# A transformer block on eight cores: engine orders from tables of positions, masks broadcast from SBUF, and x2's low part read from PSUM

## The chip, the cores and the metric

One Trainium2 chip, all 8 cores. Each core takes one sequence of the batch (512 tokens, 128 features) and computes the whole block for it; the cores exchange nothing. The metric is the device time in microseconds of the slowest core.

## The reference, cut to what matters

```
x = x + attn(layernorm(x))           # attn(z) = causal_attention(layernorm(z)*ln_w + ln_b) @ wo + z
x = x + ffn(layernorm(x))

attn:  16 heads of width 8, causal softmax(q k^T / sqrt(8)) v
ffn:   gate = x @ W_gate                                  # 8 experts
       mask = softmax(gate where gate >= second largest)  # 0 for the other six
       h    = relu(x @ W1[e] + b1[e])                     # 512 hidden values, every expert
       y    = h @ W2[e] + b2[e]
       out  = mean over e of (y * mask[e])
```

All eight experts are computed for all tokens, and `mask` weighs them.

## The kernel before, in words

**Parts of the work.** The tokens are worked on in two halves of 256. The attention has 8 stages (half, group of four heads); for each stage and head TensorE computes scores for the maxima (step MX, L1032), VectorE reduces them (L844), TensorE computes the transposed scores (ST, L1057), ScalarE takes exponentials (EX, L719), GpSimd masks them (PM, L638), and TensorE multiplies by the values (PV, L1074). NMT, Q2, OC, NT, AT, WO, X1, XN2, X2T and X2L are the small steps between: the negated maxima (NMT) and their copy (Q2), the copy of the values' sum (OC), its normalising (NT), the output product (WO), the second layer norm (X1 on VectorE L871 to L882 and on GpSimd L648, XN2), its transpose (X2T) and the split of x2 into a high and a low part (`x2_hi` by ScalarE, X2L L894 by VectorE: `x2_lo = x2_t - x2_hi`). KP, QP, KS and QS make keys and queries; KP and QP split them in the same way (L819 is the subtraction, with one operand in PSUM). SyncE copies the keys of most groups from SBUF to SBUF (L561), 32 partitions of 1 KB in each DMA.

**The experts.** The first layer is cut into 56 chunks of 128 hidden values (tokens: one half for experts 0 to 4 and 7, all 512 for experts 5 and 6). For chunk n TensorE does L1 n (L1125 to L1127), ScalarE or VectorE writes the hidden value twice, rounded and full (HID n; L757 and L761, or L932 and L936), GpSimd or VectorE takes the difference, the low part (HL n, L537), and TensorE does L2 n (L1143 to L1146) into one of two sum banks. After four chunks VectorE combines the sum with the expert's mask (CB m; L951 multiplies, L955 adds); CB 0 to 4 are experts 0 to 4 of the first half, CB 5 to 9 the same of the second half. L2 of sum m+2 waits for CB m, because it takes its bank. The first layer runs ahead of the second by ten chunks (LAG), in four PSUM banks, each free when HID has read it.

**The masks.** VectorE makes `m_tok` from the gates (GT, GE), TensorE transposes it (MKT, L1108), ScalarE copies it to `m_t` (8 partitions, one for each expert, L749). SyncE then stores `m_t` to a DRAM tensor `masks` (L575), waits for that, and broadcasts the rows over 128 partitions with two DMAs a half (L583): experts 0 and 1 into `junk`, 2 to 7 into the later part of `p`, which must be free of the attention first.

**The weights.** SyncE loads the expert weights in eight pieces of 512 KB into two buffers `w_raw` (L567, L569); each waits until GpSimd has made the low parts (W, L644) of the piece before the last. ScalarE (L731) or VectorE (L852) casts the high parts; step W n is one half of a piece.

**What sets the order.** Every engine runs its steps in order and waits on semaphores. The orders are lists made by four functions (`tensor_plan` L170, `scalar_plan` L200, `vector_plan` L223, `pool_plan` L248) that go slot by slot (a slot is a stage and a head, 32 in all) and then chunk by chunk, and place the other steps by small dictionaries (`TENSOR_AT`, `TENSOR_BY` and so on). PSUM banks are given out in the order of TensorE's list; `work_read` says which semaphore frees the bank of a step. The lines that matter for the combines:

```
dve.wait_ge(l2_done, C * n + C)
for half in range(first // HALF, (first + tokens) // HALF):
    dve.wait_ge(masks_loaded[half][0 if e < 2 else 1], 16)
```

Of the kernel before, what the change touches and what calls it, by code (L numbers as in the profile page):

```python
# [106 lines left out]
TENSOR_AT = {("QS", 2): (0, 0), ("KS", 3): (0, 1), ("KP", 1): (0, 2), ("VP", 0): (0, 3), ("QP", 1): (0, 3), ("QS", 3): (1, 0),  # L110
# [28 lines left out]
POOL_BY = {("X1", 1): 8}

W_HEADS = [(0, 0), (1, 2), (2, 3), (3, 0), (3, 3), (4, 0), (4, 1), (4, 3), (5, 1), (5, 2), (6, 0), (6, 3)]
W_CHUNKS = [19, 26, 28, 35]
W_ON = ["vector", "vector", "scalar", "scalar", "scalar", "vector", "scalar", "vector", "scalar", "vector", "scalar", "vector",
        "scalar", "scalar", "scalar", "scalar"]


def placed(table, at):

    return [(step[0],) + SPREADS[step[1]] if step[0] in ("KS", "QS") else step for step in table if table[step] == at]


# [17 lines left out]

def tensor_plan():  # L170

    plan = [("WARM", WARM), ("YT", 0), ("WARM", FILLER), ("KP", 0), ("QP", 0), ("WARM", FILLER)]
# [2 lines left out]
    for t, h, scores in slots():
        late = t // G
        before = (t - 1) // G
        parts = [("PV", t - 1, b) for b, at in enumerate(PV_AT[before]) if at == h] if t > 0 else []
        if h == NMT_AT[late] and t < LAST:
            plan.append(("NMT", t + 1))  # L180
        if h == NT_AT[late] and t > 1:
            plan.append(("NT", t - 2))
        if (t, h) == (0, 1):
            plan.append(("YT", 1))
        first = scores[:1] + [("ST", t, h, 0)] if MX_FIRST[late] and t + h > 0 else [("ST", t, h, 0)] + scores[:1]
        plan += first + parts[:1] + scores[1:]
        if late:
            plan.append(("ST", t, h, 1))
        plan += parts[1:] + placed(TENSOR_AT, (t, h))
# [8 lines left out]


def scalar_plan():  # L200

# [20 lines left out]

def vector_plan():  # L223
# [4 lines left out]
    for t, h, scores in slots():  # L228
        plan += scores
        if h == NTV_AT[t // G] and t > 1:  # L230
            plan.append(("NT", t - 2))
        plan += split(W_HEADS, 0, (t, h), "vector") + placed(VECTOR_AT, (t, h))
    plan += [("HL", n) for n in range(FILL - 1) if LO_ON[n] == "vector"] + [("NT", LAST - 1)]
    for n in range(FILL, NCH + LAG + 2):
        plan += placed(VECTOR_BY, n)
        plan += split(W_CHUNKS, len(W_HEADS), n, "vector")
        if n < NCH and HID_ON[n] == "vector":
            plan.append(("HID", n))
        if 0 <= n - 1 < NCH and LO_ON[n - 1] == "vector":
            plan.append(("HL", n - 1))  # L240
        done = n - LAG - 1
        if done >= 0 and done % C == C - 1:
            plan.append(("CB", done // C))
# [51 lines left out]
def moe_block_kernel(nc, x, ln_w, ln_b, wqkv, wo, w_gate, w1, b1, w2, b2, out):  # L295
# [891 lines left out]
```

## Time and profile before

| what | value |
|---|---|
| time, median of 3 runs (lowest to highest) | 125.39 us (125.23 to 125.95) |
| the profiled execution, its own time | 125.36 us |
| its span (slowest core, from first to last instruction) | 123.6 us |
| spans of cores 0 to 7 | 122.4, 123.6, 120.2, 123.3, 123.6, 122.9, 120.5, 123.2 us |
| busy: TensorE, VectorE, ScalarE, GpSimd | 110.0, 99.4, 79.0, 89.8 us |
| moved by DMA | 8.07 MB |

Times are in microseconds from the start of the span unless marked ns. PE is TensorE's matmuls and PEld its weight loads, DVE is VectorE, ACT ScalarE, POOL GpSimd, SPq the queue of SyncE that issues DMAs. L12 is line 12 of the kernel. TensorE's matmuls are pipelined and their ends modelled, so a full PE row is not a PE at its peak. The attention lasts to about 66 us, with the first expert chunks in its last stage; the experts fill the rest.

### The profile page before, as it was taken

The numbers are of one execution on the slowest core, as the hardware profiler recorded it, in microseconds if no ns is written. First come the engines' busy times: TensorE is split into PE (matmuls) and PEld (weight loads), VectorE is DVE, ScalarE is ACT, GpSimd is POOL, SyncE is SP. The second block draws the span as 40 slices with busy tenths as digits, with TensorE's granted clock in tenths as the row PEclk, the third lists the DMA queues.
The fourth block names the chain that finished last, engine by engine and source line by source line (L and its number), as shares of the span: only waits on it lengthen the run. The fifth ranks groups of instructions, "written<-read, shape, count | busy, mean of one in ns | idle before, by whom it ended". The sixth has DMA issues, their size and how long they took to land.

```text
span 123.6 us, 2762 instructions; the slowest of 8 cores (120.2 to 123.6 us)
## 1 busy us (share of the span) xinstructions
PE 110.0 (89%) x847; PEld 91.7 (74%) x847; DVE 99.4 (80%) x299; ACT 79.0 (64%) x186; POOL 89.8 (73%) x115
## 2 busy tenths in 40 slices
PE   4879989999999699999799999889798499999971
PEld 4767779886877457756667889689797488988860
DVE  5596979777999487796887768999991699899981
ACT  2215658866967877687575577795799368976200
POOL 7399939788878566648426825979999599999800
PEclk9999999999999999999999999999999999999998
DMA  2530010134643516150150257000019900000002
GB/s 85 134 129 0 11 35 11 48 102 131 200 123 100 156 38 152 27 166 0 23 152 3 34 104 185 22 0 3 11 33 63 229 14 0 0 5 0 0 0 85
DMA packets 10429, 8.07 MB, mean 65 GB/s; under 512 B 1144, under 2 KB 9392, under 8 KB 10416
## 3 DMA queue, kind: packets, MB, share of 16 engines
q1 hardware_dynamic: 9984, 7.71, 25.3%
q10 hardware_dynamic: 432, 0.20, 0.6%
q8 instruction: 7, 0.11, 0.4%
q14 instruction: 6, 0.05, 0.2%
HBM read 6.84 MB, written 0.28 MB: 58 GB/s over the span
## 4 chain that ended last, share of the span: by engine, by line
PE 65%; DVE 10%; DMA 8%; issue 7%; ACT 6%; SPq 2%; POOL 1%; ACTq 0%
PE pv_ps L1074 8%; PE shared L1032 7%; PE st_ps L1057 6%; PE shared L1125 5%; DMA w_raw<-in_w_dram 5%; PE shared L1127 4%; PE shared L1126 4%; PE pv_ps L1143 3%; PE pv_ps L1146 3%; DMA early<-in_x_dram 3%; PE pv_ps L1144 3%; PE st_ps L1146 2%; PE st_ps L1144 2%; PE st_ps L1143 2%; PE shared L971 2%
## 5 line engine op out<-in xcount | busy, mean ns | idle before, releaser
L844 DVE CUSTOM_DVE_ANT_0 junk<-shared,mask 128x128 f32<-128x128 f32 (+1 forms) x64 | 28.8, 488 | 6.9 <-PE shared L1032 5.1
L719 ACT ACTIVATE p<-st_ps 128x384 f32<-128x384 f32 (+1 forms) x48 | 24.4, 528 | 6.7 <-PE st_ps L1057 6.4
L638 POOL TENSOR_SCALAR_AFFINE_SELECT p<-p 128x256 f32<-128x256 f32 x32 | 13.4, 428 | 12.7 <-ACT p L719 12.6
L644 POOL TENSOR_TENSOR w_lo<-w_raw,w_hi 128x512 fp32r<-128x512 f32 x16 | 20.7, 1295 | 1.8 <-ACT w_hi L731 1.4
L1032 PE MATMUL shared<-kz,q 128*128 128x128 f32 (+1 forms) x64 | 20.4, 369 | 0.7 <-DVE qn L844 0.5
L1057 PE MATMUL st_ps<-q,kz 128*128 128x256 f32 x96 | 19.1, 281 | 0.0
L1057 PEld LDWEIGHTS st_ps<-q,kz 128*128 128x128 f32 x96 | 15.7, 189 | 3.2 <-ACT p L719 1.2
L537 POOL TENSOR_TENSOR kz<-p,kz 128x256 fp32r<-128x256 f32 (+1 forms) x15 | 14.7, 995 | 2.8 <-DVE p L936 2.8
L1125 PE MATMUL shared<-x,w_lo 128*128 128x256 f32 (+1 forms) x44 | 14.0, 318 | 2.1 <-DVE p L936 1.5
L1032 PEld LDWEIGHTS shared<-kz,q 128*128 128x128 f32 x64 | 10.6, 189 | 5.2 <-issue 3.9
L757 ACT ACTIVATE kz<-shared,b_t 128x256 fp32r<-128x256 f32 (+1 forms) x17 | 8.6, 503 | 8.8 <-PE shared L1127 8.8
L1074 PE MATMUL pv_ps<-p,v_op 128*32 128x256 f32 (+1 forms) x192 | 13.0, 354 | 0.4 <-ACT o_sb L726 0.4
L1127 PE MATMUL shared<-x,w_hi 128*128 128x256 f32 (+1 forms) x44 | 13.0, 295 | 0.0
L1126 PE MATMUL shared<-x,w_hi 128*128 128x256 f32 (+1 forms) x44 | 13.0, 294 | 0.0
L537 POOL TENSOR_TENSOR kq<-p,q 128x256 fp32r<-128x256 f32 (+1 forms) x12 | 11.2, 954 | 1.7 <-DVE p L936 1.7
L537 POOL TENSOR_TENSOR kz<-early,kz 128x256 fp32r<-128x256 f32 x15 | 12.3, 841 | 0.0
L1125 PEld LDWEIGHTS shared<-x,w_lo 128*128 128x128 f32 x44 | 8.3, 188 | 3.6 <-DVE p L936 2.3
L955 DVE TENSOR_TENSOR attn<-attn,o_sb 128x256 f32<-128x256 f32 (+1 forms) x12 | 8.7, 727 | 0.4
L761 ACT ACTIVATE p<-shared,b_t 128x256 f32<-128x256 f32 (+1 forms) x17 | 9.0, 531 | 0.0
L1126 PEld LDWEIGHTS shared<-x,w_hi 128*128 128x128 f32 x44 | 8.3, 189 | 0.2
L982 PE MATMUL st_ps<-ident 128*128 128x128 f32 x34 | 7.0, 377 | 1.6 <-POOL ident L598 1.6
L1127 PEld LDWEIGHTS shared<-x,w_hi 128*128 128x128 f32 x44 | 8.3, 188 | 0.2
(143 smaller groups left out, 303.3 us busy)
## 6 DMA issues: line engine op xcount, KB each, us to landing
w_raw<-in_w_dram SPq DMA_DIRECT2D x8, 512.0 KB, 4.5
p<-masks SPq DMA_DIRECT2D x2, 768.0 KB, 9.1
kz<-x SPq DMA_DIRECT2D x24, 32.0 KB, 1.9
junk<-masks SPq DMA_DIRECT2D x2, 256.0 KB, 6.5
early<-in_x_dram SPq DMA_DIRECT2D x2, 128.0 KB, 3.2
out_dram<-xr SPq DMA_DIRECT2D x2, 128.0 KB, 1.9
wqkv_s<-in_wqkv_dram ACTq DMA_DIRECT2D x1, 192.0 KB, 3.1
wo_s<-in_wo_dram SPq DMA_DIRECT2D x1, 64.0 KB, 3.4
```

The costliest lines, as they stand in the source:

```text
L537: engine.tensor_tensor(h_lo[n % RING][:, 0:tokens], hr[n % RING][:, 0:tokens], h_hi[n % RING][:, 0:tokens].bitcast(F32), ALU.subtract).the ...
L638: g.affine_select(out=v, in_=v, compare_op=ALU.is_ge, fill=0.0, base=0, pattern=[[0, 2], [1, P]], channel_multiplier=-1).then_inc(p_masked, 1)
L644: g.tensor_tensor(w_lo[:, n, part], w_raw[:, at % WRAW, part], w_hi[:, n, part].bitcast(F32), ALU.subtract).then_inc(w_lo_ready, 1)
L719: a.activation(p[:, s % 2, h, 4 * u:4 * u + w // P, :].rearrange("p b q -> p (b q)"), st_ps[:, n % 2, 0:w], ACT.Exp, scale=scale).then_inc ...
L761: a.activation(hr[n % RING][:, 0:tokens], l1_banks[L1_BANK[n]][:, 0:tokens], ACT.Relu, bias=b_t[:, e * C + c:e * C + c + 1]).then_inc(hidd ...
L844: last = v.tensor_tensor_reduce(out=junk[:, n % 2, at:at + w], in0=bank_of(step)[:, at:at + w], in1=mask[:, S - w:S], op0=ALU.add, op1=ALU ...
L1032: last = t.matmul(bank_of(step)[:, at:at + w], q1[:, g, i * P:(i + 1) * P], kz[:, g, h, 0:w], start=True, stop=True)
L1057: last = t.matmul(st_ps[:, n % 2, at:at + tiles * P], kz[:, g, h, j * P:(j + 1) * P], q2[:, s % 2, first:first + tiles * P], start=True, s ...
L1074: last = t.matmul(pv_ps[R * h:R * h + R, s % 2, first:first + tiles * P], v_op[:, j, HG * g + h, :], p[:, s % 2, h, 4 * u + at // P:4 * u ...
L1125: t.matmul(bank, w1_of(w_lo, e, c), x2_hi[:, cols], start=True, stop=False)
L1126: t.matmul(bank, w1_of(w_hi, e, c), x2_lo[:, cols], start=False, stop=False)
L1127: t.matmul(bank, w1_of(w_hi, e, c), x2_hi[:, cols], start=False, stop=True).then_inc(l1_filled, 1)
```

## The change

1. The four lists are made by rules that give each step a position (a number), and a table for each engine (`TENSOR_MOVED`, `SCALAR_MOVED`, `VECTOR_MOVED`, `POOL_MOVED`) that gives some steps another one; the list is sorted by position. The steps are the same, on the same engines. What comes out in another order, among others: on TensorE second-layer chunks stand in runs of one to four (L2 31 to 34 after L1 41, say, where `L2 n` and `L1 n+10` took turns), first-layer chunks likewise, and products with the values (PV) in pairs; on VectorE HID 23, 27 and 31 stand ahead of HL 21, 25 and 29, GT 1 ahead of CB 1, GE 1 behind CB 2, CB 6 to 9 one or more places later, XN2 1 ahead of CB 0; on ScalarE MKT 0 behind OC 7 (it was ahead of HID 6), MKT 1 ahead of HID 25 (it was behind HID 26 and W 13), W 6 behind QS 7, EX 4.2.0 and EX 4.2.1; on GpSimd X1 (1) behind HL 8, 10, 11 and 12.
2. The DRAM tensor is gone. For each half SyncE issues eight DMAs, each from one partition of `m_t` to 128 partitions of one mask, each with a semaphore of its own, and a combine waits for its expert's.
3. X2L reads the PSUM bank of X2T in place of `x2_t`, and the bank is free when X2L is done (it was when ScalarE had copied it). `x2_t` is still written, for the gates.

```diff
+def order(rules, moved):
+
+    placed = [(moved.get(step, at), n, step) for n, (at, step) in enumerate(rules)]
+    return [step for _, _, step in sorted(placed)]
...
+TENSOR_MOVED = {('KP', 0): -0.97,
...
+    ('L2', 30): 61.4125,
+    ('L1', 38): 61.475,
+    ('L1', 39): 62.35,
+    ('L1', 41): 64.275,
+    ('L2', 31): 64.3875,
+    ('L2', 33): 64.75,
+    ('L2', 34): 65.1875,
...
+SCALAR_MOVED = {('KS', 2, 0, 256): -0.9475,
...
+    ('QS', 3, 256, 256): 18.5063,
+    ('EX', 4, 2, 1): 18.5125,
+    ('W', 6): 18.525,
...
+    ('MKT', 0): 38.114,
...
+    ('MKT', 1): 56.9449,
+    ('HID', 26): 57.2125,
...
+VECTOR_MOVED = {('MX', 0, 0, 0): -0.9225,
...
+    ('GT', 1): 49.3219,
+    ('CB', 1): 49.9625,
...
+    ('HL', 21): 57.925,
+    ('HL', 25): 59.925,
...
+    ('CB', 6): 72.6,
+    ('CB', 7): 75.05,
+    ('CB', 8): 80.6,
...
+POOL_MOVED = {('MASK',): -0.995,
...
+    ('X1', 1): 45.4195,
...
+    for n in range(NCH):
+        rules.append((SLOTS + n + 0.5, ("L2", n)))
+        if n + LAG + 1 < NCH:
+            rules.append((SLOTS + n + 0.6, ("L1", n + LAG + 1)))
...
+    return order(rules, TENSOR_MOVED)
...
-    masks = nc.dram_tensor("masks", [E, S], F32, kind="Internal").ap()
...
-        masks_stored = sem("masks_stored")
-        masks_loaded = [[sem(f"masks_loaded{half}{part}") for part in range(2)] for half in range(2)]
+        masks_loaded = [[sem(f"masks_loaded{half}{e}") for e in range(E)] for half in range(2)]
...
-                "X2T": (x2_t_ready, n + 1),
+                "X2T": (x2_lo_ready, n + 1),
...
                 sp.wait_ge(m_t_ready, half + 1)
-                sp.dma_start(masks[:, cols], m_t[:, cols]).then_inc(masks_stored, 16)
-                sp.wait_ge(masks_stored, 16 * (half + 1))
-                for part, (first, to) in enumerate(((0, junk), (2, later_masks))):
-                    if half == 0 and part == 1:
+                for e in range(E):
+                    if half == 0 and e == 2:
 
                         sp.wait_ge(o_copied, LAST + 1)
-                    count = 2 if part == 0 else E - 2
-                    source = masks[first:first + count, cols].rearrange("(a e) s -> a e s", a=1).broadcast_to([P, count, HALF])
-                    sp.dma_start(to[:, :, cols], source).then_inc(masks_loaded[half][part], 16)
+                    sp.dma_start(mb[e][:, cols], m_t[e:e + 1, cols].rearrange("a (b s) -> a b s", b=1).broadcast_to([1, P, HALF])).then_inc(masks_loaded[half][e], 16)
...
-                    v.tensor_tensor(x2_lo[:, cols], x2_t[:, cols], x2_hi[:, cols].bitcast(F32), ALU.subtract).then_inc(x2_lo_ready, 1)
+                    v.tensor_tensor(x2_lo[:, cols], bank_of(("X2T", half))[:, 0:HALF], x2_hi[:, cols].bitcast(F32),
+                                    ALU.subtract).then_inc(x2_lo_ready, 1)
...
-                        dve.wait_ge(masks_loaded[half][0 if e < 2 else 1], 16)
+                        dve.wait_ge(masks_loaded[half][e], 16)
```

## Rows read from the trace of the kernel before

**Rows 1.** The cores: span and mean granted TensorE clock of each.

```profile
core 2: 120.2 us, clock 0.986
...
core 4: 123.6 us, clock 0.997
```

**Rows 2.** Windows of 10 us: busy time (instructions) by engine, clock, DMA share, GB/s.

```profile
80.00:90.00 10.00, 8.81 (x74) 8.36 (x73) 9.72 (x25) 7.67 (x21) 8.74 (x10) 1.00 0.02 4
90.00:100.00 10.00, 7.97 (x62) 7.42 (x62) 6.39 (x13) 6.88 (x18) 8.58 (x11) 1.00 0.69 105
100.00:110.00 10.00, 10.00 (x63) 8.94 (x62) 9.47 (x15) 8.77 (x17) 10.00 (x9) 1.00 0.01 2
```

**Rows 3.** Waits, core 4: who waited for whom, us in total, times, longest.

```profile
DVE attn L951 <- issue: 3.5, 1, 3.5
...
PE pv_ps L1143 <- DVE attn L951: 2.0, 1, 2.0
...
PE shared L1125 <- DVE p L936: 1.5, 3, 0.7
...
PE shared L1041 <- ACT q L704: 1.0, 1, 1.0
```

**Rows 4.** Timeline of VectorE: start, duration, line, operation, idle before and releaser.

```profile
75.45 0.48 DVE L951 SCALAR_TENSOR_TENSOR attn<-st_ps,b_t,junk 128x256 f32<-128x256 f32 x1
...
92.83 0.47 DVE L936 TENSOR_SCALAR p<-shared,b_t 128x256 f32<-128x256 f32 x1
96.84 0.48 DVE L951 SCALAR_TENSOR_TENSOR attn<-pv_ps,b_t,junk 128x256 f32<-128x256 f32 x1 [3.54 <-issue]
...
98.36 0.48 DVE L951 SCALAR_TENSOR_TENSOR o_sb<-st_ps,b_t,junk 128x256 f32<-128x256 f32 x1
```

**Rows 5.** Timelines of ScalarE and of SyncE's queue around the masks.

```profile
69.29 0.39 ACT L726 ACTIVATE o_sb<-pv_ps 128x256 f32<-128x256 f32 x1 [0.84 <-PE pv_ps L1074]
...
87.80 0.36 ACT L749 ACTIVATE m_t<-shared 8x256 f32<-8x256 f32 x1
...
88.18 0.29 SPq L575 DMA_DIRECT2D masks<-m_t  x1
89.49 0.36 SPq L583 DMA_DIRECT2D junk<-masks  x1
```

**Rows 6.** DMA, 85 to 100 us (two rows), then 15 to 20 us: us to landing last.

```profile
p<-masks SPq DMA_DIRECT2D x1, 768.0 KB, 9.8
junk<-masks SPq DMA_DIRECT2D x1, 256.0 KB, 7.3
...
DMA packets 193, 0.14 MB, mean 28 GB/s; under 512 B 64, under 2 KB 192, under 8 KB 192
...
q1 hardware_dynamic: 192, 0.13, 10.1%
...
kz<-x SPq DMA_DIRECT2D x4, 32.0 KB, 1.8
```

**Rows 7.** Waits of TensorE on core 2, which has none for L951.

```profile
PE shared L1041 <- ACT q L704: 0.3, 1, 0.3
```

**Rows 8.** Timelines of SyncE's queue and of ScalarE around the cast W 6.

```profile
34.57 0.58 SPq L569 DMA_DIRECT2D w_raw<-in_w_dram  x1
...
40.72 0.63 ACT L731 ACTIVATE w_hi<-w_raw 128x512 fp32r<-128x512 f32 x1 [1.45 <-DMA w_raw<-in_w_dram]
```

**Rows 9.** Timeline of GpSimd: the two longest idle times of the expert stage.

```profile
75.60 0.70 POOL L648 TENSOR_TENSOR rs<-rs_in,half_neg 128x2 f32<-128x2 f32 x1 [2.73 <-DVE rs_in L882]
...
98.52 0.74 POOL L537 TENSOR_TENSOR kq<-p,q 128x256 fp32r<-128x256 f32 x1 [1.42 <-DVE p L936]
```

**Rows 10.** Groups of instructions by line and form: busy us, mean ns, idle before.

```profile
L894 DVE TENSOR_TENSOR x<-x_t,x 128x256 fp32r<-128x256 f32 x2 | 1.9, 962 | 1.4 <-ACT x_t L740 1.4
...
L819 DVE TENSOR_TENSOR kq<-shared,kq 128x256 fp32r<-128x256 f32 x4 | 1.7, 425 | 1.3 <-ACT kq L681 1.2
```

**Rows 11.** Timeline of VectorE: the last combine.

```profile
119.39 0.48 DVE L951 SCALAR_TENSOR_TENSOR o_sb<-pv_ps,b_t,p 128x256 f32<-128x256 f32 x1 [0.27 <-PE pv_ps L1146]
```

More of the change, by code:

```diff
@@ L139 @@
[L139 to L149, printed above, removed]
 def direct(step):
@@ L162, in by_heads, with mx_slots @@
     return plan
-def split(places, first, at, engine):
-    return [("W", first + n) for n, place in enumerate(places) if place == at and W_ON[first + n] == engine]
+def order(rules, moved):
+    placed = [(moved.get(step, at), n, step) for n, (at, step) in enumerate(rules)]
+    return [step for _, _, step in sorted(placed)]
+MX_AHEAD = [1, 1, 1, 1, 1, 1, 0, 2, 1, 1, 1, 1, 1, 1, 1, 1, 1, 1, 1, 1, 1, 1, 1, 1, 1, 1]
+SLOTS = HG * len(STAGES)
+def mx_slots():
+    at, m = {}, HG + LEAD
+    for slot, heads in enumerate(MX_AHEAD):
+        for n, later in enumerate(range(m, m + heads)):
+            at.update({step: slot + 0.02 * n for step in mx(later)})
+        m += heads
+    return at
@@ new lines @@
+SCALAR_MOVED = {('KS', 2, 0, 256): -0.9475,
+    ('QS', 1, 0, 256): -0.9469,
+    ('KS', 1, 0, 256): -0.9463,
+    ('QS', 2, 0, 256): -0.5494,
+    ('YT', 1): 0.1475,
+    ('KP', 1): 1.7,
+    ('EX', 0, 3, 0): 2.75,
+    ('Q2', 1): 3.0,
+    ('QP', 1): 4.0812,
+    ('KS', 0, 256, 256): 4.55,
+    ('EX', 1, 1, 0): 4.575,
+    ('QS', 3, 0, 256): 4.6,
+    ('KS', 1, 256, 256): 8.3204,
+    ('QS', 0, 256, 256): 8.3321,
+    ('EX', 1, 2, 0): 8.3438,
+    ('OC', 0): 8.3594,
+    ('EX', 1, 3, 0): 8.375,
+    ('Q2', 2): 9.234,
+    ('EX', 2, 0, 0): 9.5204,
+    ('EX', 2, 1, 0): 9.8469,
+    ('OC', 1): 9.9285,
+    ('EX', 2, 2, 0): 10.0101,
+    ('EX', 2, 3, 0): 10.4117,
+    ('W', 2): 11.275,
+    ('EX', 3, 0, 0): 12.65,
+    ('QS', 1, 256, 256): 12.6817,
+    ('QS', 2, 256, 256): 12.6818,
+    ('W', 3): 12.6819,
+    ('EX', 3, 1, 0): 15.2955,
+    ('EX', 3, 2, 0): 15.4396,
+    ('Q2', 4): 15.7278,
+    ('W', 4): 15.7847,
+    ('EX', 3, 3, 0): 15.799,
+    ('EX', 4, 0, 0): 15.8026,
+    ('B1T',): 15.8061,
+    ('OC', 2): 15.8132,
+    ('KS', 3, 256, 256): 16.2928,
+    ('EX', 4, 0, 1): 16.7723,
+    ('EX', 4, 1, 0): 17.5375,
+    ('QS', 3, 256, 256): 18.5063,
+    ('EX', 4, 2, 1): 18.5125,
+    ('W', 6): 18.525,
+    ('Q2', 5): 20.1806,
+    ('EX', 4, 3, 1): 20.1912,
+    ('OC', 3): 20.2019,
+    ('EX', 5, 0, 0): 20.7947,
+    ('EX', 5, 0, 1): 21.3875,
+    ('EX', 5, 1, 0): 21.4156,
+    ('EX', 5, 1, 1): 21.914,
+    ('EX', 5, 2, 0): 21.9718,
+    ('EX', 5, 2, 1): 22.0297,
+    ('Q2', 6): 22.3148,
+    ('W', 8): 22.3859,
+    ('EX', 5, 3, 0): 22.6,
+    ('EX', 5, 3, 1): 23.7837,
+    ('OC', 4): 23.8422,
+    ('AT', 0): 23.8617,
+    ('EX', 6, 0, 0): 24.625,
+    ('EX', 6, 0, 1): 24.65,
+    ('EX', 6, 1, 0): 24.675,
+    ('Q2', 7): 27.525,
+    ('EX', 6, 3, 0): 27.5375,
+    ('X2T', 0): 27.5438,
+    ('OC', 5): 27.975,
+    ('EX', 7, 0, 0): 28.05,
+    ('EX', 7, 0, 1): 28.75,
+    ('EX', 7, 1, 0): 29.5375,
+    ('EX', 7, 2, 0): 29.7875,
+    ('EX', 7, 2, 1): 29.9062,
+    ('GE', 0): 30.7265,
+    ('EX', 7, 3, 0): 31.5469,
+    ('OC', 6): 31.5485,
+    ('HID', 6): 32.005,
+    ('OC', 7): 36.078,
+    ('MKT', 0): 38.114,
+    ('HID', 10): 42.125,
+    ('AT', 1): 42.3312,
+    ('W', 12): 43.1375,
+    ('X2T', 1): 48.25,
+    ('HID', 16): 48.4375,
+    ('HID', 17): 48.625,
+    ('GE', 1): 49.3875,
+    ('HID', 20): 50.3125,
+    ('HID', 21): 53.8625,
+    ('MKT', 1): 56.9449,
+    ('HID', 26): 57.2125,
+    ('HID', 28): 57.2437,
+    ('W', 13): 62.1812,
+    ('HID', 30): 63.2125,
+    ('W', 14): 66.075,
+    ('HID', 36): 67.4,
+    ('HID', 38): 69.4,
+    ('W', 15): 73.65,
+    ('HID', 54): 85.65}
@@ new lines @@
+VECTOR_MOVED = {('MX', 0, 0, 0): -0.9225,
+    ('KS', 1, 0, 256): -0.905,
+    ('W', 0): -0.8688,
+    ('MX', 1, 0, 0): -0.8675,
+    ('MX', 1, 1, 0): -0.5528,
+    ('MX', 1, 2, 0): 2.0312,
+    ('MX', 1, 3, 0): 2.1375,
+    ('VP', 0): 2.2438,
+    ('KP', 1): 2.35,
+    ('MX', 2, 1, 0): 2.95,
+    ('QP', 1): 4.1312,
+    ('MX', 2, 2, 0): 5.275,
+    ('MX', 2, 3, 0): 5.8468,
+    ('W', 1): 6.4187,
+    ('MX', 3, 0, 0): 7.7555,
+    ('MX', 3, 1, 0): 8.0,
+    ('MX', 3, 2, 0): 8.2069,
+    ('MX', 3, 3, 0): 8.8659,
+    ('VP', 1): 9.8609,
+    ('NT', 0): 9.8681,
+    ('MX', 4, 0, 0): 9.9729,
+    ('MX', 4, 1, 1): 12.08,
+    ('MX', 4, 3, 0): 13.15,
+    ('MX', 4, 3, 1): 14.38,
+    ('MX', 5, 0, 1): 15.4637,
+    ('W', 5): 15.9058,
+    ('MX', 5, 1, 1): 16.3117,
+    ('NT', 1): 16.5025,
+    ('MX', 5, 3, 0): 16.9134,
+    ('NT', 2): 17.2336,
+    ('MX', 5, 3, 1): 17.5538,
+    ('MX', 6, 0, 0): 17.7922,
+    ('MX', 6, 1, 0): 19.4937,
+    ('MX', 6, 2, 0): 19.5538,
+    ('MX', 6, 2, 1): 21.0012,
+    ('W', 7): 21.2506,
+    ('MX', 6, 3, 0): 21.8229,
+    ('MX', 6, 3, 1): 22.3953,
+    ('W', 9): 22.5025,
+    ('MX', 7, 1, 0): 22.6422,
+    ('NT', 3): 23.3174,
+    ('MX', 7, 1, 1): 23.6238,
+    ('X1', 0, 0): 25.041,
+    ('MX', 7, 2, 1): 25.0739,
+    ('X1', 0, 1): 25.1069,
+    ('MX', 7, 3, 0): 25.1234,
+    ('X1', 0, 2): 25.1399,
+    ('X1', 0, 3): 25.5025,
+    ('NT', 4): 27.925,
+    ('HID', 0): 28.425,
+    ('HID', 1): 28.9656,
+    ('GT', 0): 29.1473,
+    ('HID', 2): 29.6925,
+    ('W', 11): 31.8757,
+    ('NT', 5): 34.0589,
+    ('HID', 3): 34.2223,
+    ('GE', 0): 34.7125,
+    ('HID', 4): 34.7377,
+    ('HID', 5): 34.763,
+    ('HL', 1): 36.1711,
+    ('NT', 6): 37.5609,
+    ('HL', 5): 38.9506,
+    ('HID', 7): 40.6625,
+    ('NT', 7): 41.05,
+    ('X1', 1, 2): 45.3195,
+    ('X1', 1, 3): 45.3428,
+    ('HL', 9): 45.3661,
+    ('HL', 13): 45.3894,
+    ('XN2', 1): 45.4825,
+    ('CB', 0): 46.48,
+    ('HID', 15): 47.4775,
+    ('GT', 1): 49.3219,
+    ('CB', 1): 49.9625,
+    ('HL', 17): 50.1063,
+    ('HID', 19): 50.25,
+    ('CB', 2): 50.9625,
+    ('GE', 1): 55.3312,
+    ('HID', 27): 57.8125,
+    ('HL', 21): 57.925,
+    ('HL', 25): 59.925,
+    ('HID', 31): 61.8125,
+    ('CB', 5): 62.2032,
+    ('HL', 29): 62.5938,
+    ('HL', 33): 68.5,
+    ('HID', 35): 69.0,
+    ('HL', 37): 69.5,
+    ('HID', 39): 71.05,
+    ('CB', 6): 72.6,
+    ('CB', 7): 75.05,
+    ('CB', 8): 80.6,
+    ('HL', 49): 83.0593,
+    ('CB', 9): 83.9827,
+    ('HID', 51): 84.9062,
+    ('CB', 10): 86.7531,
+    ('HID', 55): 87.6765,
+    ('HL', 53): 88.6,
+    ('OT', 1): 144.5}
@@ new lines @@
+POOL_MOVED = {('MASK',): -0.995,
+    ('W', 0): -0.865,
+    ('XR', 0): -0.1825,
+    ('PM', 0, 1): 2.4844,
+    ('PM', 1, 0): 3.75,
+    ('PM', 1, 1): 4.1875,
+    ('W', 1): 8.0,
+    ('PM', 1, 3): 8.25,
+    ('PM', 2, 1): 8.875,
+    ('XR', 1): 9.0,
+    ('PM', 2, 3): 10.75,
+    ('W', 2): 11.0,
+    ('W', 3): 13.3,
+    ('PM', 3, 0): 13.4,
+    ('PM', 3, 2): 14.95,
+    ('PM', 3, 3): 14.9875,
+    ('W', 4): 15.025,
+    ('W', 5): 15.0625,
+    ('PM', 4, 0): 16.64,
+    ('W', 6): 19.0,
+    ('PM', 4, 2): 19.25,
+    ('W', 7): 19.9262,
+    ('PM', 5, 0): 20.9381,
+    ('PM', 5, 1): 21.95,
+    ('PM', 5, 2): 22.2,
+    ('W', 8): 23.593,
+    ('PM', 6, 0): 23.6859,
+    ('X1', 0): 24.9,
+    ('PM', 6, 1): 25.7,
+    ('W', 9): 27.7858,
+    ('W', 10): 28.4062,
+    ('PM', 6, 3): 28.4531,
+    ('HL', 0): 29.375,
+    ('PM', 7, 0): 29.8125,
+    ('PM', 7, 1): 30.25,
+    ('W', 11): 33.5807,
+    ('PM', 7, 3): 35.0,
+    ('HL', 2): 35.25,
+    ('X1', 1): 45.4195,
+    ('HL', 20): 51.625,
+    ('HL', 27): 59.25,
+    ('HL', 28): 62.0,
+    ('W', 13): 62.25,
+    ('HL', 34): 67.25,
+    ('HL', 35): 67.625,
+    ('W', 14): 69.125,
+    ('HL', 38): 69.75,
+    ('W', 15): 73.5,
+    ('HL', 55): 87.0}
@@ L174, in tensor_plan @@
     plan += [("WARM", 4), ("NMT", 0)] + [step for m in range(HG, HG + LEAD) for step in mx(m)]
[L175 to L189, printed above, removed]
@@ L227, in vector_plan @@
     plan += [step for m in range(HG, HG + LEAD) for step in mx(m)]
[L228 to L243, printed above, removed]
```

360 lines of the change are left out of this document (295 added, 65 removed), and 4 rows, old and new, of the table TENSOR_AT.

## The prediction, made before the changed kernel was run

> **What bounds the kernel now.** I read first the spans of the cores, because the time is that of the slowest core. The reader should see that the cores run the same program at nearly the same clock, and yet core 2 ends at 120.2 us and core 4 at 123.6 [rows 1]; core 6 ends at 120.5 (table above). Something takes 3.1 to 3.4 us on one core and not on another. The sum below is made against the profiled execution: 125.36 us, of which 123.6 are the span and 1.8 lie around it. The median of the runs shown is 125.39, so the same.
>
> Next the windows of the second half [rows 2]. TensorE is busy 8.81 of 10 us, then 7.97, then 10.00. Where it is full it is the bound. GpSimd is as full from 100 us on (10.00 of 10), and VectorE nearly (9.47). So this stage is tight on three engines, and a gain for one is only a gain if the other two can follow.
>
> Then the list of waits [rows 3]. VectorE stands 3.5 us once ahead of a combine (L951), released by no engine ("issue"), and TensorE stands 2.0 us behind that combine. TensorE waits 1.5 us in three waits for VectorE's hidden values (L936), and 1.0 us once for ScalarE's q1 copy (L704).
>
> The timeline of VectorE places the first [rows 4]: a hidden chunk begins at 92.83, and the next work is the combine at 96.84 which reads `junk`. That is CB 5, expert 0 of the second half. What it lacked is a mask. ScalarE wrote `m_t` at 87.80; SyncE stored it to DRAM at 88.18, waited for the store, and issued the broadcasts at 89.49 [rows 5]. That one took 7.3 us to land [rows 6], so 96.8: the same moment. Core 2 has no such wait of TensorE at all, and 0.3 us instead of 1.0 for L704 [rows 7]. This explains the 3.3 us between the cores: DMA whose speed differs from core to core.
>
> The wait for L704 is a DMA too [rows 8]. SyncE issued a weight load at 34.57. ScalarE stood 1.45 us for that load, from 39.3 until its cast W 6 began at 40.72; the q1 copy QS 7 is queued behind that cast.
>
> **The change, part by part.** *Masks.* Removed: for each half the store to DRAM, the wait for it and two broadcasts. Added: eight DMAs for each half, each of which reads one row of `m_t` in SBUF and writes 128 KB. SyncE's issues go from 6 to 16, at 0.36 us each (the row at 89.49) some 3 us of a queue that has nothing else to do until the output: nothing. The store and its wait, 1.31 us (88.18 to 89.49), go. What one such DMA takes is not in the trace. From below: the SBUF-to-SBUF copies of K, 32 KB, land in 1.8 us [rows 6]. The nearest row for size and destination is the DRAM broadcast of the second half: 1 MB, the last of it landed 9.8 us after its issue, so 1.2 us for 128 KB. I take 2.5 us for the first mask and 1.2 for each later one. From above see the rival with a serial source. With `m_t` at about 88.2 or earlier, the first mask lands at 91, and CB 5 wants it at 93.2. The combines after it are 1.5 us apart or more (96.84 and 98.36 are the closest), so all others are in time. Gain: TensorE's 2.0 us. The first half's MKT moves behind OC 7 on ScalarE, which ended at 69.7; the first combine ran at 75.5 [rows 4], and a mask sent at 70 lands at 72.5, so nothing.
>
> Is there room for these 2.0 us? GpSimd stood 1.42 us in the same stretch, and before that 2.73 us for the layer norm's power [rows 9]. The table puts X1 (1) behind the low parts 8, 10, 11 and 12, four operations of 0.7 us or so, whose inputs are ready. They fill the 2.7 us, and the power itself comes where it came before. So GpSimd can give 4 us, and I count the 2.0 in full, with nothing of its own for this move.
>
> *The cast W 6* moves behind QS 7 and two exponentials. Gain: TensorE's 1.0 us [rows 3]. Where the stall goes: the exponentials of stage 4, head 3 now stand behind the cast, when the load has landed anyway (40.7). The loads themselves are gated by the casts and by GpSimd's low parts, of which some are one place later; I charge nothing, with 1.0 us as the other end.
>
> *x2's low part* (X2L) reads the PSUM bank instead of `x2_t`. The form with two SBUF inputs takes 962 ns; the same subtraction with one input in PSUM (L819) takes 425 [rows 10]. That is 0.54 us, twice. The bank is held until X2L has read it, some 0.5 us longer; its next holders (NT 5, MKT 1) come 2 us later, so nothing. The first chunk of each half waits for X2L, but TensorE has second-layer work beside the second one. I take 0.5, with ends 0 and 1.1.
>
> *HID ahead of HL, combines later, second-layer chunks in runs.* TensorE's 1.5 us for L936 are waits for a bank of the first layer, freed by VectorE's hidden values, which stand behind low parts and combines. In the table HID 23, 27 and 31 stand ahead of HL 21, 25 and 29. Ends: 0 and 1.5. I take 0.7, since VectorE itself is busy 9.72 of 10 us from 80 to 90 and can reorder but not shed.
>
> *The rest of the tables* (scores and values of the attention in pairs, NMT and NT earlier or later by a place or two): no wait above 0.5 us answers to it. I take 0.3, between a loss of 1.5 and a gain of 1.5.
>
> Sum: 2.0 + 1.0 + 0.5 + 0.7 + 0.3 = 4.5 us. 125.36 - 4.5 = 120.9 us. As a test: the first two, 3.0 us, are what cores 2 and 6 already lack, and they end 3.1 to 3.4 us earlier.
>
> **Rivals.** *Only the DMA waits go.* The tables' other moves balance out. Then every core is like core 2: 125.36 less 3.3 is 122.0 us. For it: the stage is tight on three engines, and a new order sheds no work.
>
> *GpSimd becomes the bound.* Second-layer chunks in runs shorten the lead of the first layer (at L2 34 it is 7 chunks, where it was 10), and each needs GpSimd's low part. If GpSimd gains only the 1.42 us that it stood, the time is 125.36 - 1.4 = 124.0. Against it stand the 2.7 us ahead of X1 (1).
>
> *One source row is read one packet at a time (slower).* All 128 packets of a mask read the same partition, and all eight rows lie in partitions 0 to 7. The copies of K, which run beside each other from 32 partitions, kept the engines busy for 10.1% of 16 x 5 us, 8.1 us for 192 packets, 64 of them small [rows 6]: 42 to 63 ns for 1 KB. If the packets of a mask follow each other, a mask takes 128 x 42 ns = 5.4 us. Sixteen from 70 us on end at 156. The last combine needs the last one; from there to the end of the span it is 4.2 us [rows 11], and 1.8 around it: 162 us. It decides from about 3 us a mask: only then are the first half's masks not through by 88 and the second half's first not there at 93. For it: no row reads one partition so often. Against it: the broadcast from DRAM read the same bytes 128 times too and moved 1 MB in 9.8 us.
> The Trainium skill has a rule that says so (SBUF — State Buffer, "Door 1: The DMA port swizzle"): DMA reaches each group of eight partitions through one port, and four partitions gave 27.6 GB/s; an estimate by that page is 4.8 us a mask and a time of some 152 us, and no row here shows it.
>
> *The runs starve the banks (slower).* Three first-layer chunks in a row take TensorE 3 x 0.35 us, and each needs a bank that ScalarE or VectorE frees in about 0.8 us. Half a microsecond of wait at some ten such runs is 5 us: 125.36 - 3.3 + 5 = 127.
>
> *The tables give it all back:* 3.3 us gained and 3 lost in smaller waits, 125.1.
>
> **How the numbers follow.** The forecast's own case 0.53, only the DMA waits 0.20, GpSimd bound 0.06, given back 0.05, serial source 0.12, starved banks 0.04. Predicted: 120.9 us. The low end takes every gain at its upper bound: 2.0 + 1.0 + 1.1 + 1.5 + 1.5 = 7.1, so 118.3. The high end takes in the cases up to 125.1 and what a run scatters, 125.5. Outside lie the two slower cases and a small part below. By 0.5%, about what a measurement of this kernel can tell from no change (0.6 us), faster is 0.53 + 0.20 + 0.06 = 0.79, the same 0.05, slower 0.16.
>
> **What would show it.** Right: no wait of VectorE for a mask in L951 (before 3.5 us); the spans of the eight cores within 1.5 us of each other; mask DMAs that land in 2 to 4 us; L1041 without its 1.0 us; X2L at about 0.43 us; GpSimd without 2.7 us of idle ahead of L648. Wrong: mask DMAs landing 5 us apart, with VectorE standing at every combine from CB 5 on; or TensorE's waits for L936 longer than 1.5 us in sum; or GpSimd full from 76 us to its last low part, with TensorE waiting for it in L1146.

## The result and the profile after

The changed kernel takes 147.6 us (147.4 to 147.9), the kernel before 125.5 in the same runs: ratio 1.174, 95% interval 1.168 to 1.180. It is slower by 22 us where 120.9 was forecast. The profiled execution has a span of 145.6 us, and now all eight cores end within 1.2 us of each other (144.4 to 145.6). The prediction named such closeness as a sign of being right; here it means that every core stands for the same masks (15.7 to 16.6 us once, on each).

The list of waits of the changed kernel (us in total, times, longest) answers to [rows 3]:

```profile
ACT kz L1194 <- PE shared L1565: 21.1, 8, 16.4
DVE attn L1389 <- issue: 16.5, 1, 16.5
POOL kq L978 <- DVE p L1374: 16.3, 1, 16.3
...
PE pv_ps L1581 <- DVE attn L1389: 14.7, 1, 14.7
...
DVE o_sb L1389 <- issue: 6.1, 3, 3.1
```

The wait that the change was to remove, 3.5 us ahead of the combine of the second half's expert 0, has become 16.5 us, and every engine stands behind it once for as long: TensorE 14.7, ScalarE and GpSimd 16.4 and 16.3. The chain that ended last is 37% "SPq L1020" and 11% "DMA p<-m_t", that is the mask DMAs: from 67.36 us, when the first of them is issued, to 138.66 it holds them and, between them, steps of 0.05 us or less. Its last pieces (start, us, what):

```profile
113.51 4.95 SPq L1020
...
118.51 3.93 SPq L1020
...
122.48 15.98 DMA p<-m_t
...
138.66 0.76 DVE o_sb L1389
```

The queue of SyncE and VectorE's timeline show the masks one by one:

```profile
67.36 1.20 SPq L1020 DMA_DIRECT2D junk<-m_t  x2
68.60 26.45 SPq L1020 DMA_DIRECT2D p<-m_t  x6
95.10 9.88 SPq L1020 DMA_DIRECT2D junk<-m_t  x2
105.02 24.87 SPq L1020 DMA_DIRECT2D p<-m_t  x6
```

```profile
79.53 0.48 DVE L1389 SCALAR_TENSOR_TENSOR o_sb<-pv_ps,b_t,junk 128x256 f32<-128x256 f32 x1 [2.10 <-issue]
84.70 0.48 DVE L1389 SCALAR_TENSOR_TENSOR o_sb<-st_ps,b_t,p 128x256 f32<-128x256 f32 x1 [3.10 <-issue]
...
112.06 0.48 DVE L1389 SCALAR_TENSOR_TENSOR attn<-pv_ps,b_t,junk 128x256 f32<-128x256 f32 x1 [16.52 <-issue]
```

Six issues take 26.45 us together, where one took 0.36 us before [rows 5]: SyncE stands in them, at the pace of the transfers. The combines of the first half come about 5 us apart, the pace of the masks. The second half's first issue, possible at 89.1 us (`m_t` is written at 88.74), goes out at 95.10, and its mask is there at 112.06. The DMA page of the stretch from 70 to 73 us, with the mask rows of the profile's page below it:

```profile
DMA packets 77, 0.08 MB, mean 25 GB/s; under 512 B 3, under 2 KB 77, under 8 KB 77
...
q1 hardware_dynamic: 77, 0.08, 77.7%
```

```profile
p<-m_t SPq DMA_DIRECT2D x12, 128.0 KB, 16.3
...
junk<-m_t SPq DMA_DIRECT2D x4, 128.0 KB, 14.2
```

77 packets in 3 us are one in 39 ns. A packet is on its way for 0.777 x 48 / 77 = 0.48 us where a copy of K took 0.04 to 0.06 [rows 6]: the engines are busy or waiting 77.7% of the time and yet move 25 GB/s in all. 128 packets are 5.0 us a mask. From 70.98 on each issue takes 4.9 to 5.0 us, except for three of 4.22, 3.41 and 3.93 us (at 85.88, 105.02 and 118.51), so that the sixteen masks take about 71 us, 4.4 each.

The long stall also shows in the clock. Windows (busy us of each engine, then granted clock, DMA share, GB/s):

```profile
90.00:95.00 5.00, 5.00 (x43) 4.81 (x41) 3.84 (x8) 4.84 (x13) 4.28 (x5) 1.00 0.80 26
95.00:112.00 17.00, 2.59 (x21) 2.19 (x19) 0.54 (x2) 3.00 (x8) 2.48 (x4) 0.72 0.77 34
112.00:120.00 8.00, 7.40 (x40) 7.01 (x41) 5.12 (x11) 3.85 (x8) 5.55 (x6) 0.74 0.82 26
```

TensorE is granted 1.00 while it works, 0.72 on average over the stretch in which it stands, and 0.74 in the 8 us after it, so part of that time at the lower of its two levels, 1.2 GHz in place of 2.4. That this costs time at the end is not shown: the chain runs through the mask DMAs alone in all of this stretch.

Two smaller things are as the change wanted them. X2L with PSUM takes 0.42 us (0.96 before, [rows 10]):

```profile
L1331 DVE TENSOR_TENSOR x<-shared,x 128x256 fp32r<-128x256 f32 x2 | 0.8, 420 | 0.6 <-ACT x_t L1177 0.6
```

and GpSimd's idle time ahead of the power in the second half's second layer norm is 0.26 us (2.73 before, [rows 9]):

```profile
72.47 0.81 POOL L1085 TENSOR_TENSOR rs<-rs_in,half_neg 128x2 f32<-128x2 f32 x1 [0.26 <-DVE rs_in L1319]
```

### The profile page after: what moved, and what is told of

Read it like the earlier page. It is cut to its first block, busy times and chain, and to the rows that moved or that the text cites. A ratio compares the mean times of both kernels' runs of the same rounds, so it can differ in the third digit from the quotient of the medians.

```text
span 145.6 us, 2772 instructions; the slowest of 8 cores (144.4 to 145.6 us)
## 1 busy us (share of the span) xinstructions
PE 114.0 (78%) x847; PEld 96.6 (66%) x847; DVE 90.4 (62%) x299; ACT 78.5 (54%) x186; POOL 86.9 (60%) x115
## 4 chain that ended last, share of the span: by engine, by line
SPq 39%; PE 34%; DMA 13%; DVE 4%; POOL 4%; issue 3%; ACT 2%; DVEq 0%; POOLq 0%
SPq L1020 37%; DMA p<-m_t 11%; PE st_ps L1495 7%; PE shared L1470 7%; PE pv_ps L1512 6%; DMA kz<-x 2%; PE shared L1409 2%; PE st_ps L1420 2%; PE shared L1437 2%; PE shared L1452 1%; DVE o_sb L1389 1%; POOL kz L1053 1%; POOL kz L1038 1%; SPq L1002 1%; DVE attn L1393 1%
## 5 line engine op out<-in xcount | busy, mean ns | idle before, releaser
L978 POOL TENSOR_TENSOR kq<-p,q 128x256 fp32r<-128x256 f32 (+1 forms) x12 | 10.5, 882 | 21.5 <-DVE p L1374 16.3
L1581 PE MATMUL pv_ps<-kz,w_lo 128*128 128x256 f32 x20 | 6.6, 328 | 19.2 <-DVE attn L1389 14.7
L1470 PE MATMUL shared<-kz,q 128*128 128x128 f32 (+1 forms) x64 | 17.8, 352 | 0.8 <-DVE qn L1281 0.7
L1581 PEld LDWEIGHTS pv_ps<-kz,w_lo 128*128 128x128 f32 x20 | 4.1, 207 | 20.3 <-DVE attn L1389 14.9
L1495 PEld LDWEIGHTS st_ps<-q,kz 128*128 128x128 f32 x96 | 14.6, 189 | 4.3 <-issue 2.2
L1563 PE MATMUL shared<-x,w_lo 128*128 128x256 f32 (+1 forms) x44 | 14.9, 339 | 0.4 <-DVE p L1374 0.3
L1564 PE MATMUL shared<-x,w_hi 128*128 128x256 f32 (+1 forms) x44 | 14.0, 318 | 0.0
L1565 PE MATMUL shared<-x,w_hi 128*128 128x256 f32 (+1 forms) x44 | 13.9, 316 | 0.0
L1512 PE MATMUL pv_ps<-p,v_op 128*32 128x256 f32 (+1 forms) x192 | 11.6, 351 | 0.0
L1389 DVE SCALAR_TENSOR_TENSOR attn<-pv_ps,b_t,junk 128x256 f32<-128x256 f32 x1 | 0.5, 484 | 16.5 <-issue 16.5
L1563 PEld LDWEIGHTS shared<-x,w_lo 128*128 128x128 f32 x44 | 9.5, 217 | 1.2 <-DVE p L1374 0.8
L1194 ACT ACTIVATE q<-shared,b_t 128x256 fp32r<-128x256 f32 (+1 forms) x8 | 4.3, 534 | 10.7 <-PE shared L1565 10.7
L1564 PEld LDWEIGHTS shared<-x,w_hi 128*128 128x128 f32 x44 | 9.5, 215 | 0.2
## 6 DMA issues: line engine op xcount, KB each, us to landing
p<-m_t SPq DMA_DIRECT2D x12, 128.0 KB, 16.3
```

The costliest lines, as they stand in the source:

```text
L978: engine.tensor_tensor(h_lo[n % RING][:, 0:tokens], hr[n % RING][:, 0:tokens], h_hi[n % RING][:, 0:tokens].bitcast(F32), ALU.subtract).the ...
L1194: a.activation(h_hi[n % RING][:, 0:tokens], l1_banks[L1_BANK[n]][:, 0:tokens], ACT.Relu, bias=b_t[:, e * C + c:e * C + c + 1]).then_inc(hi ...
L1470: last = t.matmul(bank_of(step)[:, at:at + w], q1[:, g, i * P:(i + 1) * P], kz[:, g, h, 0:w], start=True, stop=True)
L1495: last = t.matmul(st_ps[:, n % 2, at:at + tiles * P], kz[:, g, h, j * P:(j + 1) * P], q2[:, s % 2, first:first + tiles * P], start=True, s ...
L1512: last = t.matmul(pv_ps[R * h:R * h + R, s % 2, first:first + tiles * P], v_op[:, j, HG * g + h, :], p[:, s % 2, h, 4 * u + at // P:4 * u ...
L1563: t.matmul(bank, w1_of(w_lo, e, c), x2_hi[:, cols], start=True, stop=False)
```

## The experiments

**Which part costs.** e1 is the kernel before with the new mask DMAs only:

```diff
-    sp.dma_start(masks[:, cols], m_t[:, cols]).then_inc(masks_stored, 16)
...
+    for e in range(E):
...
+        sp.dma_start(mb[e][:, cols], m_t[e:e + 1, cols]...broadcast_to([1, P, HALF]))
```

> The kernel before with one part of the change: the masks go from one partition of m_t each, by sixteen SBUF-to-SBUF DMAs. Theory A (these DMAs are the whole slowdown): in the changed kernel sixteen masks took 71 us from 68.6 to 139.3, so with the old orders they end at the same place: time 145 to 150 us, each mask 4.9 us behind the one before. Theory B (the new orders cost time too, and the masks only part of it): clearly under 145 us.

146.9 us, ratio to the kernel before 1.176 (1.168 to 1.183). Theory A holds: the masks alone give the whole slowdown. e2 is the other side, the changed kernel with the DRAM tensor, the store and the two broadcasts put back:

> The changed kernel with the masks by DRAM again, so orders and X2L alone. Theory A: no slowdown is left. The prediction's terms for these parts (1.0 for the cast W 6, 0.5 for X2L, 0.7 for HID ahead, 0.3 for the rest) say 2.5 us off 125.4: 123.0, between 121.5 and 125.0; the wait for the second half's mask stays, about 2 us of TensorE, or less as MKT 1 comes earlier on ScalarE. Theory B: 126 us or more.

122.9 us, ratio 0.980 (0.976 to 0.984): 2.5 us faster, the size that the terms gave. The mask wait is partly there still: SyncE's junk broadcast goes out at 85.35 and the combine that needs it runs at 91.52, after 2.22 us of idle (3.54 before, [rows 4]):

```profile
91.52 0.48 DVE L1395 SCALAR_TENSOR_TENSOR attn<-pv_ps,b_t,junk 128x256 f32<-128x256 f32 x1 [2.22 <-PE st_ps L1590]
```

The row names TensorE, but the broadcast took 6.1 to 6.4 us to land on this core, so until the same moment. `m_t` of the second half is written at 83.56 (87.80 before, [rows 5]); MKT 1 comes earlier in ScalarE's order. So the orders themselves remove a part of what was counted for the new DMAs.

**Why the masks are slow.** e3 changes where the bytes are read. The transpose that makes `m_t` is given sixteen copies of the eight columns, so that partition p holds expert p mod 8, and a mask DMA reads sixteen partitions:

```diff
-        m_tok = sb("m_tok", [P, T, E])
-        m_t = sb("m_t", [E, S])
+        m_tok = sb("m_tok", [P, T, P // E, E])
+        m_t = sb("m_t", [P, S])
...
-  m_t[e:e + 1, cols].rearrange("a (b s) -> a b s", b=1).broadcast_to([1, P, HALF])
+  m_t[e:P:E, cols].rearrange("j (b s) -> j b s", b=1).broadcast_to([P // E, E, HALF])
...
+                    for i in range(2 * half, 2 * half + 2):
+                        last = v.tensor_scalar(m_tok[:, i, :, :], gsel[:, i, :].rearrange("p (a e) -> p a e", a=1).broadcast_to([P, P // E, E]),
+                                               gsum[:, i:i + 1], 1.0 / E, ALU.mult, ALU.mult)
```

> The changed kernel, but each mask row stands in sixteen partitions (e, e+8, ... e+120), made by the same transpose from a wider m_tok, and each mask DMA reads all sixteen, each 8 times. Same bytes, same destinations, same number of DMAs and packets. Theory A1 (reads of one partition, or of few that lie together, follow each other): a mask takes well under 1.5 us more than the one before, the first lands within 3 us, and the time is 120 to 122 us as forecast for the change. Rival A2 (an SBUF-to-SBUF broadcast with a step of 0, or a DMA of 128 packets of this kind, is slow wherever it reads): still 4.9 us a mask, 147 us. The Trainium skill (SBUF — State Buffer, Door 1: The DMA port swizzle) has these sixteen partitions on eight ports; by that page A1 holds.

122.1 us, ratio 0.973 (0.970 to 0.977). The spans of the cores are 119.4 to 120.3 us, and no core waits for a mask. The mask DMAs of e3, from 70 to 75.5 us:

```profile
q1 hardware_dynamic: 1152, 1.05, 82.7%
...
p<-m_t SPq DMA_DIRECT2D x6, 128.0 KB, 2.5
junk<-m_t SPq DMA_DIRECT2D x1, 128.0 KB, 2.4
```

A mask lands in 2.5 us, and eight of them, 1 MB, pass in those 5.5 us. Same bytes, same destinations, same count: what was slow is the reading of one place, not the broadcast as such (rival A2 falls).

The copies have a price. Beside e2, which has the same orders and the masks by DRAM, the slowest core gains and the fastest loses. Two cores of e2, then two of e3:

```profile
core 3: 117.7 us, clock 0.983
...
core 7: 120.7 us, clock 0.986
```

```profile
core 0: 119.4 us, clock 0.983
...
core 6: 120.3 us, clock 0.986
```

The fastest core ended at 117.6 to 118.2 us in the six runs of e2 and at 118.7 to 119.5 in those of e3. VectorE needs 1.05 to 1.18 us for `m_tok` in each half (0.48 in e2), TensorE stands 1.5 to 2.2 us for it (0.4 to 1.0), and the first half's `m_t` is written at 67.6 to 68.4 us (66.3 to 67.1). That these are the loss of the fastest core is likely, and was not tried apart.

One partition, or a group of neighbours? e5 and e6 read four copies of a row, 32 times each, from partitions 16e to 16e+3 or from 16e, 16e+4, 16e+8 and 16e+12:

```diff
+  e5: m_t[16 * e:16 * e + 4, cols]      ...broadcast_to([4, P // 4, HALF])
+  e6: m_t[16 * e:16 * e + 16:4, cols]   ...broadcast_to([4, P // 4, HALF])
```

> As e3, but the sixteen copies of an expert's row lie in partitions 16e to 16e+15, and a mask DMA reads four neighbours of them, 16e to 16e+3, 32 times each. It tells whether the reads follow each other in one partition or in a group of neighbours. Theory P (each single partition serves one read at a time): four partitions give four times the rate, 1.2 us a mask. Theory G (the limit is that of a group which holds the four neighbours): still 4.9 us a mask and a time near 147 us. The Trainium skill (SBUF — State Buffer, Door 1: The DMA port swizzle) puts the four on one port: G.

> As e5, but the four partitions read are 16e, 16e+4, 16e+8 and 16e+12. Same form of DMA, same number of reads of each partition, so the way in which the DMA is cut over the engines is the same as in e5. Theories P and G both say 1.2 to 2 us a mask and a time of 121 to 123 us; a third, that a DMA whose source has four rows runs on few engines and is slow for that, says that e5 and e6 are alike.

One run each: 134.9 us together, 122.3 apart. So neither P nor G holds in its plain form, and the third theory falls at once. The DMA queue from 70 to 73 us (packets, MB, share of 16 engines), of e5:

```profile
q1 hardware_dynamic: 67, 0.07, 21.4%
```

and of e6:

```profile
q1 hardware_dynamic: 275, 0.27, 26.8%
```

A packet takes 0.214 x 48 / 67 = 153 ns together and 0.268 x 48 / 275 = 47 ns apart, with the same cut over the engines. Apart, a mask takes 1.4 us (95 GB/s). At the start four neighbours do share one limit. But over the whole run e5 moved a mask in 2.9 us (1.70 MB between the first issue at 68.6 and 107 us, which is 13 masks), faster than one row did. e9 asks whether masks of different groups overlapped there; all experts read partitions 0 to 3, so expert 0's weights are used for all (the other seven are left out):

> As e5, but the mask DMAs of all eight experts read the same four neighbours, partitions 0 to 3 (so every expert gets the weights of expert 0: a part of the computation is left out). In e5 the four engines of a DMA took 153 ns for a packet of 1 KB at first and less later, and a mask 2.9 us and not 4.9. Theory G': the limit is that of a group of neighbours, and e5 was faster because an engine that is ahead reads the next expert's row in another group. Then here nothing can overlap: 150 ns a packet throughout, 4.8 us a mask, 145 to 149 us. Theory Q: four partitions are read at some 45 GB/s whatever lies beside them: 2.9 us a mask and 135 us again. The Trainium skill (SBUF — State Buffer, Door 1: The DMA port swizzle) gives 16e to 16e+3 two ports by turns, which is G'.

168.5 us in one run. The DMA page of e9 from 80 to 90 us, in the middle of the masks:

```profile
DMA packets 231, 0.23 MB, mean 23 GB/s; under 512 B 8, under 2 KB 231, under 8 KB 231
...
q1 hardware_dynamic: 231, 0.23, 21.6%
```

0.216 x 160 / 231 = 150 ns a packet, throughout, and the combines of the first half come 5.8 us apart (76.20, 82.01, 87.84). Theory G' holds in its mechanism; its size was short, 168.5 and not 145 to 149. It took four engines as always busy (150 x 128 / 4 = 4.8 us a mask), and they are busy 3.5 of 4 (21.6% of 16). In the changed kernel rows 0 to 3 and 4 to 7 lie in two groups, and where one set follows the other they overlap: from 70 to 84 us it moves 25 to 28 GB/s, from 84 to 90 33 to 48, then 26 again. Without that it would be slower still.

The Trainium skill (SBUF — State Buffer, "Door 1: The DMA port swizzle") has partitions 0 to 3 on one port and 4 to 7 on another, and puts 16e to 16e+3 on ports 0 and 8 by turns for experts 0 to 3 and on ports 1 and 9 for experts 4 to 7. The five forms of source agree with that map, and the 2.9 us a mask of e5 are half of the 5.8 of e9. The Trainium skill gives 27.6 GB/s for four partitions on one port in the same section. Measured were 25 GB/s in the changed kernel and 23 in e9.

**What the orders are worth.** e7, e8 and e11 take one move each out of e3, by one or a few entries of the tables (in e7, X1 (1) comes ahead of HL 8, its place before the change):

```diff
e7:
-    ('X1', 1): 45.4195,
e8:
-    ('W', 6): 18.525,
e11:
-    ('HL', 21): 57.925,
-    ('HL', 25): 59.925,
+    ('HL', 25): 57.8,
...
-    ('HL', 29): 62.5938,
+    ('HL', 29): 61.8,
```

> As e3, but GpSimd's X1 (1) stands again ahead of HL 10 to 12 and the rest, where it was before the change (behind HL 8). The prediction gave this move nothing of its own, and only room of 2.7 us for the other gains. Theory (GpSimd is one of the bounds of the expert stage): GpSimd stands some 1.5 to 2.5 us again, and the time is 0.5 to 2 us above e3 (122.1). Rival (the idle time is not on the path): within 0.3 us of e3.

Ratio to the kernel before 0.987 (0.983 to 0.991) beside e3's 0.973: 1.7 us. GpSimd stands 3.56 us ahead of the power again:

```profile
75.22 0.81 POOL L1084 TENSOR_TENSOR rs<-rs_in,half_neg 128x2 f32<-128x2 f32 x1 [3.56 <-DVE rs_in L1318]
```

The move for which the prediction counted nothing is among those that count.

> As e3, but ScalarE's cast W 6 stands again ahead of QS 7 and the two exponentials. The prediction gave this move 1.0 us. If that was right: ScalarE's wait for the weight load of 1 to 1.5 us is back with TensorE's wait of about 1 us behind it, and the time is 0.7 to 1.2 us above e3. Rival (the wait was given back later, since the weights are what the next pieces wait for, or the load has landed by then in the new order): within 0.3 us of e3.

Ratio 0.990 (0.984 to 0.995): 2.1 us above e3 where 0.7 to 1.2 were expected. The wait for the load is back, 2.83 us on the slowest core, 0.2 to 1.8 on the others:

```profile
42.22 0.63 ACT L1167 ACTIVATE w_hi<-w_raw 128x512 fp32r<-128x512 f32 x1 [2.83 <-DMA w_raw<-in_w_dram]
```

The load's own time differs from core to core, and the time of the kernel is that of the worst.

> As e3, but on VectorE the low parts HL 21, 25 and 29 stand ahead of HID 23, 27 and 31 again. The prediction gave this move 0.7 us (ends 0 and 1.5). If right: TensorE's waits for L1374 (L936 before) return with 0.5 to 1.5 us and the time is 0.4 to 1.5 us above e3. Rival: within 0.3 us of e3, ratio to the kernel before 0.971 to 0.976 as e3.

Ratio 0.988 (0.982 to 0.994): 1.8 us above e3. But not by the way that was named. TensorE's waits, two rows of e11 and then the same two of e3:

```profile
PE shared L1546 <- DVE m_tok L1360: 3.0, 2, 2.1
...
PE shared L1563 <- DVE p L1374: 1.2, 1, 1.2
```

```profile
PE shared L1547 <- DVE m_tok L1361: 1.5, 2, 0.9
PE shared L1564 <- DVE p L1375: 1.0, 1, 1.0
```

TensorE waits as long as in e3 for the hidden values, and twice as long for `m_tok`: HL 21 went ahead of GE 1 as well, and so held up the transpose MKT 1. What HID ahead of HL is worth by itself stays open.

**The two other parts alone, on the old orders.**

```diff
e4:
-  v.tensor_tensor(x2_lo[:, cols], x2_t[:, cols], ...)
+  v.tensor_tensor(x2_lo[:, cols], bank_of(("X2T", half))[:, 0:HALF], ...)
```

> The kernel before with X2L reading PSUM and nothing else. X2L takes 0.43 us where it took 0.96, twice. Theory A (it is on the path of the first expert chunk): 0.3 to 1.0 us off, 124.4 to 125.1. Rival (TensorE has other work there): no change within 0.3 us.

Ratio 0.996 (0.991 to 1.000), about 0.6 us: as expected, at the edge of what can be told. e10 is the kernel before with e3's masks:

> The kernel before with masks by SBUF from sixteen partitions (as e3), orders and X2L as before. It sizes the prediction's first term, 2.0 us for the wait of the second half's mask, by itself. Theory (term right): 123.0 to 124.0 us beside 125.4 to 126.1 of the kernel before, all cores within 1.5 us of each other, and no wait of VectorE for a mask. Rival (GpSimd, full from 98 us on, holds the end where it is): within 0.7 us of the kernel before.

Ratio 0.992 (0.988 to 0.996), 1.0 us. No core waits for a mask any more, but the spans still lie 3.2 us apart (119.4 to 122.6), with the ScalarE wait for the weight load at 0.3 to 1.5 us on four of them. The 1.0 us is half of the term, and it is net of what the sixteen copies cost; the wait alone may be worth more. Either wait by itself spreads the cores. In e10 they are 3.2 us apart already at the first combine (73.09 to 76.28). In the kernel before they are 1.5 apart there (74.61 to 76.08) and 4.6 apart at the combine behind the late mask (92.36 to 96.92). e8 brings the spread back (119.7 to 123.3) by the cast W 6 alone.

**A last step.** TensorE of e3 stands 0.94 and 0.54 us for `m_tok`; e12 moves two entries (MKT 0 from 32.105 to 32.14, MKT 1 from 49.323 to 49.39):

> As e3, with TensorE's transposes of the gates one or two places later: MKT 0 behind the four products PV 7, MKT 1 behind L1 25 and 26. In e3 TensorE stands 0.94 and 0.54 us for m_tok there (L1547), while the masks then land more than 2 us before a combine wants them. If TensorE is the bound at both places: 0.5 to 1.3 us under e3, ratio to the kernel before 0.963 to 0.969. Rival (GpSimd or VectorE hold the end): within 0.3 us of e3.

Ratio 0.971 (0.968 to 0.975), 121.8 us: within 0.3 us of e3, so the rival holds. TensorE's wait there fell to 0.4 us and the end did not follow. e3 and e12 both beat both kernels.

## Why the prediction was wrong, by its own steps

- *The mask's price* was the failed step: "I take 2.5 us for the first mask and 1.2 for each later one", from the DRAM broadcast, as the nearest row for size and destination. The near row was near in the wrong thing. In the changed kernel a mask takes 4.9 us while one set of rows is read, and 4.4 on the average of all sixteen. What differs from that row is the source, and e3 (2.5 us), e5, e6 and e9 show that the source decides, with the same destinations and bytes. With this price "all others are in time" fell too: VectorE stood 16.5 us for the second half's first mask.
- *SyncE's issues*, put at nothing because its queue "has nothing else to do", took 26.45 us for six. The second half's first one went out 6 us late for that. The transfers ahead of it were under way all that time, so what this adds to the price of the masks is not shown.
- *The rival with a serial source* had the mechanism, with a chance of 0.12. Its argument against, that the DRAM broadcast read the same bytes 128 times too, compares two different memories. Its packet, 42 ns, was measured at 39. It gave 5.4 us a mask (4.4 on average) and 162 us (147.6), by that packet and because it let no masks overlap; e9, in which none can, took 168.5. Its threshold of "about 3 us a mask" was too high: 2.9 in e5 costs some 12 us beyond e3, and 1.4 in e6 nothing. Its own conditions give less, 18 us for eight masks (70 to 88), so 2.3.
- *The terms of the sum.* The masks were put at 2.0 and gave 1.0 on the old orders, net of the copies (e10). The cast W 6 was put at 1.0 and gave 2.1 (e8). X2L was put at 0.5 and gave 0.6 (e4). The orders and X2L together were put at 2.5 and gave 2.5 (e2), and this agreement is luck: of its parts W 6 was twice its term, X1 (1) was not in it, and a part of the mask wait went with them. The whole sum of 4.5 came out as 3.3 in e3, which is the change with the source of the masks mended. The parts by themselves (with e7 and e11) come to 7.2 us, more than the whole; that each removes cover from the others is likely, and was not tried apart.
- *X1 (1)* was counted as room and not as gain; it is worth 1.7 us (e7). The room was the gain.
- *The test by the cores* was right on the spread: with both DMA waits gone or small the cores lie 0.9 us apart (e3), while the mask wait leaves 3.0 (e2) and the wait for the weight load 3.2 (e10) and 3.6 (e8). As a measure of the two terms it misled: 3.1 to 3.4 us on one core were to bear out 3.0 us in the sum, and the wait for the weight load was worth twice its term, the masks by this means half of theirs.

## What to carry to other kernels

When a transfer is swapped for another, price it by the row that matches in what changed, not in size; here the source went from a DRAM row to one SBUF partition, the right row did not exist, so the two ends of the range should have been two cases of nearly equal weight. Spread a broadcast's source over partitions that do not lie together (here four apart was enough), and count the copies: here sixteen cost 0.7 us of VectorE for each half (`m_tok` 1.05 to 1.18 us where it was 0.32 to 0.40) and made TensorE wait for them. And a queue of sixteen DMAs in one order passes a lateness of the first on to all that follow, here 16.5 us from masks that were 1 to 3 us late at first.

## What the runs showed that was not expected

Reads of one SBUF partition by sixteen DMA engines ran at 25 GB/s in all. Four neighbouring partitions did no better (23 GB/s with four engines). Four that lie four apart moved 1 KB in 47 ns on each of four engines, as fast as a copy of K (42 to 63 ns). SyncE's queue itself stood: six issues in 26.45 us. And the granted clock of TensorE fell to 0.72 over a stretch of 17 us in which it worked 2.6 us.
